# GpSimd takes the softmax's row maximum over four ranges by itself

## The chip, the core and the metric

The kernel runs on one core of a Trainium2 chip. The metric is the time of one execution on the device in microseconds (us). A core has five engines that run their own instruction streams and meet only at semaphores: TensorE (PE, matrix products), VectorE (DVE), ScalarE (ACT), GpSimd (POOL) and SyncE (SP, which here issues transfers). GpSimd issues transfers too.

## The reference

Two layers of a graph network on 4096 nodes with 512 features, each with a layer norm ahead of it and a residual. The first is attention with 8 heads over a dense mask `adj`; the second takes, for each node, the mean over its first 64 neighbours and passes it through a linear map.

```python
h = jnp.maximum(_layernorm(x), 0.0)
# layer 0: per head, q = h * 64 ** -0.5, k = x2, v
scores = jnp.einsum('hnd,hmd->hnm', q, k)
scores = jnp.where(adj > 0, scores, -9e15)
attn = jax.nn.softmax(scores, axis=-1)
x = x + jnp.einsum('hnm,hmd->hnd', attn, v)
# layer 1
h = jnp.maximum(_layernorm(x), 0.0)
x = x + _L1_gnn_ref(h, adj, W_nb, b_nb, W_line, b_line, 64)
```

The softmax needs the maximum of each row over 4096 columns before its exponentials. The change is about that maximum.

## The kernel before

The program has three parts: inputs and layer norm (to about 76 us), attention (to about 2400 us), and layer 1. Only attention is touched.

Attention goes in 128 *steps* (8 heads, 16 blocks of 256 rows), a step in 4 *cycles*, 512 cycles in all. A cycle treats two tiles of 32 rows. For each tile the 4096 columns are cut into four *ranges* of 1024, and the four ranges lie on the four quarters of the 128 partitions: partition 32 r + i holds row i in range r. So the maximum of a row is spread over four partitions, one in each quarter, and has to be brought together.

What the engines do for cycle n:

- TensorE makes the two tiles of scores into `ps` (L393), then the work of older cycles: transposes (L413), the products with the values (L446), a fold once in a step (L422).
- VectorE adds the mask to each tile and takes the maximum over the tile's columns in the same instruction (`masked`, L734). The maxima of the two tiles m = 0, 1 land in `cmax`, one value for each partition. Then it transposes the two tiles of cycle n-1 (L492), which it can do once ScalarE has made their exponentials. Between those two transposes it takes the maximum over the four ranges from `laid` into `top` and negates it (L495), once GpSimd has laid them side by side (`s_laid`).
- GpSimd waits for the two masked tiles (`s_msk`), copies the four quarters of `cmax` side by side into `laid` (L650, four copies), waits for `top`, and copies `top` into each of the four quarters of `nmax` (L655, four copies), which releases ScalarE (`s_max`).
- ScalarE makes the two exponentials of cycle n-1 with `nmax` as the bias (L535), each with a row sum into `rsum`.

Once in a step GpSimd also adds the row sums over the ranges in the same manner (four copies into `laid_sums`, L666, two additions, L670 and L674) and in the next cycle copies the result to four quarters (L686). Its order in a cycle is fixed by the code: the maximum, the sums if it is their cycle, and in the first 56 cycles two transfers that load the adjacency (L140), which wait until VectorE has converted an earlier half of a mask (L149). That conversion is VectorE's last work in each of the first 60 cycles.

The score memory `ps` holds two tiles, so TensorE can begin a tile's scores when VectorE has masked the tile two before it.

Of the kernel before, what the change touches and what calls it, by code (L numbers as in the profile page):

```python
# [10 lines left out]
ALU = mybir.AluOpType  # L11
# [3 lines left out]
P = 128  # L15
# [5 lines left out]
RB = 2  # L21
# [300 lines left out]
def attention(nc, ctx, c, adj, x2t, v, q_scr, mask_scr, att_scr, layer_1):  # L322
# [3 lines left out]
    def sb(name, shape, dt=F32):  # L326
        return ctx.enter_context(nc.sbuf_tensor(name, shape, dt))
# [15 lines left out]
    cmax = sb("cmax", [P, 2, 2])  # L343
    laid = sb("laid", [QT, RANGES, 2])
    top = sb("top", [QT, 2])
    laid_sums = sb("laid_sums", [QT, RANGES, TILES])
# [4 lines left out]
    rsum = sb("rsum", [P, 2, TILES])  # L351
# [31 lines left out]
    with nc.Block() as block:  # L383
# [85 lines left out]
        def _(dve):  # L469
            def cycle(p, k, converting=False):  # L470
                n, s, a, w, there = cycle_at(p, k, 0)
                if there:
# [7 lines left out]
                    for m in range(2):  # L480
# [4 lines left out]
                               mask[RB * a + b][:, j % TPB * TW:(j % TPB + 1) * TW], cmax[:, k % 2, m:m + 1])\  # L485
                            .then_inc(s_msk, 1)
                u, _, older, v, before = cycle_at(p, k, 1)
                for m in range(2):
# [4 lines left out]
                    if there and m == 0:  # L493
                        dve.wait_ge(s_laid, n + 1)
                        dve.tensor_reduce(top[:, :], laid[:, :, :].rearrange("p r m -> p m r"), AX.X, ALU.max,  # L495
                                          negate=True).then_inc(s_top, 1)
# [25 lines left out]
        def _(act):  # L522
            def cycle(p, k):
# [5 lines left out]
                if before:  # L529
                    act.wait_ge(s_max, u + 1)  # L530
                    if w == 0:
                        ge(act, s_sum, s - 1)
                    for m in range(2):
                        j = 2 * w + m
                        act.activation(pr[a][:, j, :], pr[a][:, j, :], ACT.Exp, bias=nmax[:, (k - 1) % 2, m:m + 1],  # L535
                                       accum_out=rsum[:, a, j:j + 1]).then_inc(s_exp, 1)
# [87 lines left out]
        def _(pool):  # L624
# [18 lines left out]
            def cycle(p, k):  # L643
# [5 lines left out]
                for r in range(RANGES):  # L649
                    last = pool.tensor_copy(laid[:, r, :], cmax[QT * r:QT * r + QT, k % 2, :])  # L650
                last.then_inc(s_laid, 1)
                pool.wait_ge(s_top, n + 1)
                passed(pool, s_pool_passed)
                for r in range(RANGES):
                    last = pool.tensor_copy(nmax[QT * r:QT * r + QT, k % 2, :], top[:, :])  # L655
                last.then_inc(s_max, 1)

            def add_ranges(p, k):
# [3 lines left out]
                if there and w == 0:  # L662
                    pool.wait_ge(s_exp, TILES * s + TILES)
                    passed(pool, s_pool_passed)
                    for r in range(RANGES):
                        last = pool.tensor_copy(laid_sums[:, r, :], rsum[QT * r:QT * r + QT, a, :])  # L666
# [3 lines left out]
                    pool.tensor_tensor(half_sums[:, :, :], laid_sums[:, 0:2, :], laid_sums[:, 2:4, :], ALU.add)\  # L670
# [520 lines left out]
```

## Time and profile before

| | us |
|---|---|
| median of 3 runs (3183.47 to 3185.67) | 3185.31 |
| the profiled execution's own time | 3185.55 |
| its span, first to last instruction | 3183.8 |

| engine | busy us | share of the span |
|---|---|---|
| TensorE, matrix products | 3004.6 | 94% |
| VectorE | 2846.0 | 89% |
| ScalarE | 1896.6 | 60% |
| GpSimd | 1156.6 | 36% |

The costliest groups of attention are VectorE's masked maxima (L734, 1024 of 1197 ns) and transposes (L492, 1024 of 962 ns), ScalarE's exponentials (L535, 1024 of 1142 ns), and TensorE's scores (L393). In a row of the timeline the first number is the start in us, the second the length, then engine, line, operation, and what is written and read. Square brackets give the time for which the engine stood idle before it, and what ended that. Rows of like instructions that follow each other are merged, with their count at the end; a merged row's length spans them all, so it holds the gaps between them.

### The profile page before, as it was taken

What the parts mean: (1) busy time and instruction counts of PE and PEld (TensorE: products, weight loads), DVE (VectorE), ACT (ScalarE), POOL (GpSimd) and SP (SyncE); (2) the same over time, 40 slices, a digit from 0 to 9 for tenths busy, and PEclk for the clock granted to TensorE, in tenths of its full rate; (3) what the DMA queues carried; (4) which work ended last, traced back from release to release, by engine and by line L of the source; (5) the groups of instructions that cost most, each with busy time, mean ns of one, the idle gap of its engine ahead of it and who ended that gap; (6) DMA issues with size and microseconds to landing.
All of it is one profiled execution on the core that took longest, in us unless ns stands there. A gap on an engine that the chain in (4) does not pass through costs nothing. (4 is left out here: it accounts for less than half of the span.)

```text
span 3183.8 us, 89444 instructions
## 1 busy us (share of the span) xinstructions
PE 3004.6 (94%) x30464; PEld 1555.5 (49%) x30464; DVE 2846.0 (89%) x4696; ACT 1896.6 (60%) x3128; POOL 1156.6 (36%) x5680
## 2 busy tenths in 40 slices
PE   3788899999999999999999999999997996999999
PEld 2233344444444444444444444444444442788887
DVE  5799999999999999999999999999995665899996
ACT  4455566666666666666666666666663222555553
POOL 1566644444444444444444434444441000111110
PEclk7899999999999999999999999999998998999999
DMA  9999954334443443343343434343332342888885
GB/s 266 233 209 207 208 188 158 131 132 159 136 137 122 162 137 135 129 146 133 130 158 132 135 127 158 132 136 136 135 105 72 106 115 74 178 178 183 179 181 123
DMA packets 361557, 477.65 MB, mean 150 GB/s; under 512 B 233552, under 2 KB 274512, under 8 KB 331600
## 3 DMA queue, kind: packets, MB, share of 16 engines
q1 hardware_dynamic: 280016, 389.61, 39.0%
q0 software_dynamic: 81280, 84.10, 14.4%
q8 instruction: 220, 3.60, 0.5%
q14 instruction: 41, 0.34, 0.0%
HBM read 406.32 MB, written 67.11 MB: 149 GB/s over the span
## 5 line engine op out<-in xcount | busy, mean ns | idle before, releaser
L535 ACT ACTIVATE pr<-pr,nmax 128x1024 f32<-128x1024 f32 x1024 | 1168.3, 1142 | 780.5 <-POOL nmax L655 780.5
L734 DVE CUSTOM_DVE_ANT_0 pr<-ps,mask 128x1024 f32<-128x1024 f32 x1024 | 1194.8, 1197 | 25.2 <-PE ps L393 25.1
L393 PE MATMUL ps<-k_st,q_st 64*32 64x512 f32 x16384 | 1035.0, 603 | 69.0 <-DVE cmax L734 48.5
L492 DVE STREAM_TRANSPOSE pr<-pr 128x768 f32<-128x768 f32 x1024 | 985.2, 962 | 1.6 <-ACT pr L535 1.6
L446 PE MATMUL po<-pr,v_st 128*64 128x256 f32 x6144 | 746.0, 385 | 4.8 <-DVE pr L492 4.8
L650 POOL COPY laid<-cmax 32x2 f32<-32x2 f32 x2048 | 359.9, 176 | 870.8 <-DVE cmax L734 798.1
L393 PEld LDWEIGHTS ps<-k_st,q_st 64*32 64x32 f32 x16384 | 241.4, 106 | 594.3 <-issue 593.1
L446 PEld LDWEIGHTS po<-pr,v_st 128*64 128x64 f32 x6144 | 411.2, 137 | 216.7 <-issue 31.9
L655 POOL COPY nmax<-top 32x2 f32<-32x2 f32 x2048 | 386.6, 189 | 242.7 <-DVE top L495 180.0
L1146 PE MATMUL p_o<-y_hi,keep_t 128*128 128x512 f32 x1024 | 400.4, 391 | 35.0 <-ACT keep_t L1104 35.0
L1146 PE MATMUL p_o<-y_lo,keep_t 128*128 128x512 f32 x1024 | 399.8, 390 | 0.0
L413 PEld LDWEIGHTS pt<-ident,pr 128*128 128x128 f32 x2048 | 220.4, 141 | 220.3 <-issue 201.6
L1059 DVE TENSOR_TENSOR_SCAN keep<-edge 128x4096 bf16<-128x4096 bf16 x32 | 278.1, 8691 | 37.1 <-DMA turned<-keep 14.1
L1125 POOL DMA_DIRECT2D weights<-mask_scr x128 | 70.4, 551 | 637.6 <-DVE keep L1067 366.0
L413 PE MATMUL pt<-ident,pr 128*128 128x128 f32 x2048 | 281.1, 280 | 3.2 <-ACT pr L535 3.2
L1104 ACT ACTIVATE keep_t<-turned 128x1024 fp32r<-128x1024 bf16 x128 | 136.1, 1063 | 208.5 <-PE p_o L1146 201.8
L542 ACT ACTIVATE pt_sb<-pt 128x1024 f32<-128x1024 f32 x256 | 256.5, 1002 | 1.6 <-PE pt L413 1.6
L446 PE MATMUL po<-pt_sb,v_st 128*64 128x256 f32 x2048 | 251.7, 387 | 3.5 <-issue 3.5
L1146 PEld LDWEIGHTS p_o<-y_hi,keep_t 128*128 128x128 f32 x1024 | 193.2, 189 | 76.5 <-ACT keep_t L1104 36.3
L957 PE MATMUL pl<-weights,ht 128*128 128x512 f32 x512 | 229.2, 601 | 0.0
L446 PEld LDWEIGHTS po<-pt_sb,v_st 128*64 128x64 f32 x2048 | 137.4, 137 | 166.8 <-ACT pt_sb L542 84.6
L1146 PEld LDWEIGHTS p_o<-y_lo,keep_t 128*128 128x128 f32 x1024 | 193.4, 189 | 40.3
(76 smaller groups left out, 1759.0 us busy)
## 6 DMA issues: line engine op xcount, KB each, us to landing
mask<-mask_scr SPq DMA_DIRECT2D x224, 1024.0 KB, 5.2
weights<-in_adj POOLq DMA_DIRECT2D x128, 256.0 KB, 10.7
mask_scr<-mask SPq DMA_DIRECT2D x64, 512.0 KB, 7.3
weights<-mask_scr POOLq DMA_DIRECT2D x128, 256.0 KB, 6.1
q_st<-q_scr SPq DMA_DIRECT2D x256, 64.0 KB, 4.5
q_scr<-qt SPq DMA_DIRECT2D x32, 256.0 KB, 5.6
k_st<-in_x2t POOLq DMA_DIRECT2D x16, 512.0 KB, 9.5
v_st<-in_v POOLq DMA_DIRECT2D x8, 1024.0 KB, 12.3
```

The source lines that it names most:

```text
L393: last = pe.matmul(ps[QT * r:QT * r + QT, m, half, :], q_st[dims, a, QT * j:QT * j + QT], c.k_st[e][dims, r, :], start=True, stop=True)
L413: last = pe.matmul(pt[:, m, y, :], pr[a][:, 2 * w - 2 + m, XW + y * P:XW + (y + 1) * P], c.ident[:, :], is_transpose=True, start=True, sto ...
L446: last = pe.matmul(po[half * DH:(half + 1) * DH, a, 0:ROWS], values[:, BK * w + x + half, :], moving, start=w == 0 and x == 0, stop=w == B ...
L492: dve.transpose(columns, columns).then_inc(s_xt, 1)
L535: act.activation(pr[a][:, j, :], pr[a][:, j, :], ACT.Exp, bias=nmax[:, (k - 1) % 2, m:m + 1], accum_out=rsum[:, a, j:j + 1]).then_inc(s_ex ...
L542: act.activation(pt_sb[:, a, 2 * w - 2:2 * w + 2, :, :], pt[:, :, :, :], ACT.Copy).then_inc(s_pt, 2)
L650: last = pool.tensor_copy(laid[:, r, :], cmax[QT * r:QT * r + QT, k % 2, :])
L655: last = pool.tensor_copy(nmax[QT * r:QT * r + QT, k % 2, :], top[:, :])
L734: return dve.tensor_tensor_reduce(out=out, in0=scores, in1=mask, scale=1.0, scalar=LOWEST, op0=ALU.add, op1=ALU.max, accum_out=top)
L957: last = pe.matmul(dst[:, b, :], ht[:, b, k, :], weights[:, n, k, :], start=k == 0, stop=k == KB - 1)
L1059: dve.tensor_tensor_scan(keep[:, b, :], edge[b][:, :], edge[b][:, :], -float(KEEP), ALU.add, ALU.min).then_inc(s_seen, 1)
L1146: last = pe.matmul(p_o[:, i, :], keep_t[:, g % 2, m, :], y[:, G * g + m, :], start=(g == 0 and m == 0 and s == 0), stop=(g == NG - 1 and m ...
```

## The change

GpSimd takes the maximum over the ranges itself, and VectorE's reduction is gone. `laid` disappears: `cmax` gets a place for each range, the masked maxima of all partitions land in place 0, and three copies bring the quarters 1 to 3 to places 1 to 3 of the first quarter. For each tile one instruction takes the maximum of places 0, 1 and 2, with places 1 and 2 as scalars of each partition, into `top`. Then for each tile and each quarter one instruction takes the maximum of `top` and place 3 (a scalar of each partition), multiplies by -1 and writes the quarter of `nmax`: eight instructions. `s_max` counts once for each tile, and ScalarE waits for it ahead of each exponential. The sums use `rsum` with a place for each range in the same way, with three copies instead of four.

```diff
-                    if there and m == 0:
-                        dve.wait_ge(s_laid, n + 1)
-                        dve.tensor_reduce(top[:, :], laid[:, :, :].rearrange("p r m -> p m r"), AX.X, ALU.max,
-                                          negate=True).then_inc(s_top, 1)
...
-                    act.wait_ge(s_max, u + 1)
...
+                        act.wait_ge(s_max, 2 * u + m + 1)
...
-                for r in range(RANGES):
-                    last = pool.tensor_copy(laid[:, r, :], cmax[QT * r:QT * r + QT, k % 2, :])
+                places = cmax[0:QT, k % 2, :, :]
+                for r in range(1, RANGES):
+                    last = pool.tensor_copy(places[:, r, :], cmax[QT * r:QT * r + QT, k % 2, 0, :])
                 last.then_inc(s_laid, 1)
+                pool.wait_ge(s_laid, n + 1)
+                passed(pool, s_pool_passed)
+                for m in range(2):
+                    last = pool.tensor_scalar(top[:, k % 2, m:m + 1], places[:, 0, m:m + 1], places[:, 1, m:m + 1],
+                                              places[:, 2, m:m + 1], ALU.max, ALU.max)
+                last.then_inc(s_top, 1)
                 pool.wait_ge(s_top, n + 1)
                 passed(pool, s_pool_passed)
-                for r in range(RANGES):
-                    last = pool.tensor_copy(nmax[QT * r:QT * r + QT, k % 2, :], top[:, :])
-                last.then_inc(s_max, 1)
+                for m in range(2):
+                    for r in range(RANGES):
+                        last = pool.tensor_scalar(nmax[QT * r:QT * r + QT, k % 2, m:m + 1], top[:, k % 2, m:m + 1],
+                                                  places[:, 3, m:m + 1], -1.0, ALU.max, ALU.mult)
+                    last.then_inc(s_max, 1)
...
-                    for r in range(RANGES):
-                        last = pool.tensor_copy(laid_sums[:, r, :], rsum[QT * r:QT * r + QT, a, :])
+                    for r in range(1, RANGES):
+                        last = pool.tensor_copy(rsum[0:QT, a, r, :], rsum[QT * r:QT * r + QT, a, 0, :])
```

GpSimd's queue in the cycle that holds the sums, in the stretch in which it also loads the adjacency (`weights` is the raw adjacency here). Before:

```order
L650 COPY laid<-cmax 32x2 [waits s_masked]
L650 COPY laid<-cmax 32x2 x3
L655 COPY nmax<-top 32x2 [waits s_top]
L655 COPY nmax<-top 32x2 x3
L666 COPY laid_sums<-rsum 32x8 [waits s_exp]
L666 COPY laid_sums<-rsum 32x8 x3
L670 TENSOR_TENSOR half_sums<-laid_sums 32x16 [waits s_laid_sums]
L674 TENSOR_TENSOR whole_sums<-half_sums 32x8 [waits s_half_sums]
L140 DMA weights<-in_adj 128x1x1024 [waits s_conv]
L140 DMA weights<-in_adj 128x1x1024
```

And the same place of the changed kernel:

```order
L646 COPY cmax<-cmax 32x2 [waits s_masked]
L646 COPY cmax<-cmax 32x2 x2
L651 TENSOR_SCALAR top<-cmax 32x1 [waits s_laid]
L651 TENSOR_SCALAR top<-cmax 32x1
L658 TENSOR_SCALAR nmax<-top,cmax 32x1 [waits s_top]
L658 TENSOR_SCALAR nmax<-top,cmax 32x1 x7
L670 COPY rsum<-rsum 32x8 [waits s_exp]
L670 COPY rsum<-rsum 32x8 x2
L674 TENSOR_TENSOR half_sums<-rsum 32x16 [waits s_laid_sums]
L678 TENSOR_TENSOR whole_sums<-half_sums 32x8 [waits s_half_sums]
L140 DMA weights<-in_adj 128x1x1024 [waits s_conv]
L140 DMA weights<-in_adj 128x1x1024
```

Eight copies have become three copies and ten scalar operations, `s_laid` and `s_top` are now both waits of GpSimd on itself, and the sums and the transfers stand behind them in the same queue as before.

VectorE's queue in one cycle of that stretch (the unnamed instruction from `ps` and `mask` is the masked maximum, and the one of `cmax` alone reads its result out). Before:

```order
L734 ISA pr1,cmax<-ps,mask3 128x1024 [waits s_qk]
L734 ISA cmax 128x1
L492 STREAM_TRANSPOSE pr1<-pr1 128x768 [waits s_exp]
L495 TENSOR_REDUCE top<-laid 32x2 [waits s_laid]
L492 STREAM_TRANSPOSE pr1<-pr1 128x768 [waits s_exp]
L149 TENSOR_SCALAR mask1<-weights 128x2048 [waits s_mask11,s_adj11,s_masked]
```

And of the changed kernel:

```order
L738 ISA pr0,cmax<-ps,mask0 128x1024 [waits s_qk]
L738 ISA cmax 128x1
L491 STREAM_TRANSPOSE pr0<-pr0 128x768 [waits s_exp] x2
L149 TENSOR_SCALAR mask2<-weights 128x2048 [waits s_mask21,s_adj01,s_masked]
L474 ISA
```

(`L474 ISA` prepares a register for the next cycle.) The two transposes now follow each other, and no instruction of VectorE waits for GpSimd's copies; it meets GpSimd only through ScalarE's exponentials and the sums.

## Rows read from the trace of the kernel before

**Rows 1.** The page: busy us of each engine, share, instructions.

```profile
PE 3004.6 (94%) x30464; PEld 1555.5 (49%) x30464; DVE 2846.0 (89%) x4696; ACT 1896.6 (60%) x3128; POOL 1156.6 (36%) x5680
```

**Rows 2.** Groups by line: form, count, busy us, mean ns of one, idle before.

```profile
L650 POOL COPY laid<-cmax 32x2 f32<-32x2 f32 x2048 | 359.9, 176 | 870.8 <-DVE cmax L734 798.1 <-issue 9.7
...
L535 ACT ACTIVATION_READ_ACCUMULATOR pr<-pr,nmax 128x1 f32 x1024 | 191.0, 187 | 0.0
...
L140 POOL DMA_DIRECT2D weights<-in_adj x128 | 86.1, 677 | 108.2 <-POOLq L198 42.6 <-DVE mask L149 36.6 <-DMA xs<-in_x 19.5
...
L670 POOL TENSOR_TENSOR half_sums<-laid_sums 32x16 f32<-32x16 f32 x128 | 27.0, 211 | 23.2 <-POOL laid_sums L666 23.2
...
L291 POOL TENSOR_SCALAR_AFFINE_SELECT side<-side 128x32 f32<-128x32 f32 x12 | 2.6, 213 | 1.7
...
L1181 POOL MEMSET const-float32-0.0<- 128x1 f32 x1 | 0.1, 99 | 0.4 <-issue 0.4
```

**Rows 3.** The reduction's line in three stretches: count, ns, first and last start.

```profile
L495 DVE TENSOR_REDUCE top<-laid x49: 148/149/150, 179.4 to 432.3; 32x2 f32<-32x8 f32 x49
...
L495 DVE TENSOR_REDUCE top<-laid x40: 148/149/150, 1064.3 to 1234.7; 32x2 f32<-32x8 f32 x40
...
L495 DVE TENSOR_REDUCE top<-laid x88: 148/149/151, 2020.6 to 2400.6; 32x2 f32<-32x8 f32 x88
```

**Rows 4.** Timeline of one steady cycle: VectorE, GpSimd and ScalarE.

```profile
1505.92 0.07 DVE L734 DVE_READ_ACCUMULATOR2_ANT cmax<- 128x1 f32 x1
1505.92 0.96 DVE L492 STREAM_TRANSPOSE pr<-pr 128x768 f32<-128x768 f32 x1
...
1506.16 0.83 POOL L650 COPY laid<-cmax 32x2 f32<-32x2 f32 x4 [2.33 <-DVE cmax L734]
1507.02 0.15 DVE L495 TENSOR_REDUCE top<-laid 32x2 f32<-32x8 f32 x1
1507.10 0.95 DVE L492 STREAM_TRANSPOSE pr<-pr 128x768 f32<-128x768 f32 x1
...
1507.34 0.83 POOL L655 COPY nmax<-top 32x2 f32<-32x2 f32 x4 [0.35 <-DVE top L495]
1507.99 1.17 DVE L734 CUSTOM_DVE_ANT_0 pr<-ps,mask 128x1024 f32<-128x1024 f32 x1
...
1508.20 1.15 ACT L535 ACTIVATE pr<-pr,nmax 128x1024 f32<-128x1024 f32 x1 [1.69 <-POOL nmax L655]
1508.22 0.84 POOL L666 COPY laid_sums<-rsum 32x8 f32<-32x8 f32 x4
...
1509.25 0.21 POOL L670 TENSOR_TENSOR half_sums<-laid_sums 32x16 f32<-32x16 f32 x1 [0.18 <-POOL laid_sums L666]
...
1509.63 0.19 POOL L674 TENSOR_TENSOR whole_sums<-half_sums 32x8 f32<-32x8 f32 x1 [0.18 <-POOL half_sums L670]
```

**Rows 5.** Timeline of TensorE over one step: blocks of scores.

```profile
709.95 2.12 PE L393 MATMUL ps<-k_st,q_st 64*32 64x512 f32 x32
...
714.91 1.95 PE L393 MATMUL ps<-k_st,q_st 64*32 64x512 f32 x32
...
727.43 2.09 PE L393 MATMUL ps<-k_st,q_st 64*32 64x512 f32 x32
```

**Rows 6.** Timeline in the stretch with conversions: GpSimd and VectorE.

```profile
302.54 1.35 POOL L655 COPY nmax<-top 32x2 f32<-32x2 f32 x4 [0.35 <-DVE top L495]
...
303.20 0.64 DVE L149 TENSOR_SCALAR mask<-weights 128x2048 bf16<-128x2048 bf16 x1
...
304.56 1.33 POOL L140 DMA_DIRECT2D weights<-in_adj  x2 [0.67 <-DVE mask L149]
...
313.38 0.15 DVE L495 TENSOR_REDUCE top<-laid 32x2 f32<-32x8 f32 x1 [1.38 <-POOL laid L650]
```

**Rows 7.** Waits from 180 to 430 us: total us, times, longest.

```profile
POOL laid L650 <- DVE cmax L734: 22.0, 35, 3.0
```

More of the change, by code:

```diff
@@ L342, in attention @@
     att_sb = sb("att_sb", [P, 2, RB, DH])
[L343 to L346, printed above, removed]
+    cmax = sb("cmax", [P, 2, RANGES, 2])
+    top = sb("top", [QT, 2, 2])
     half_sums = sb("half_sums", [QT, 2, TILES])
@@ L350, in attention @@
     nmax = sb("nmax", [P, 2, 2])
-    rsum = sb("rsum", [P, 2, TILES])
+    rsum = sb("rsum", [P, 2, RANGES, TILES])
     rden = sb("rden", [P, 2, RB])
@@ L484, in cycle @@
                         masked(dve, pr[a][:, j, :], ps[:, m, :, :].rearrange("p h c -> p (h c)"),
-                               mask[RB * a + b][:, j % TPB * TW:(j % TPB + 1) * TW], cmax[:, k % 2, m:m + 1])\
+                               mask[RB * a + b][:, j % TPB * TW:(j % TPB + 1) * TW], cmax[:, k % 2, 0, m:m + 1])\
                             .then_inc(s_msk, 1)
@@ L534, in cycle @@
                         j = 2 * w + m
+                        act.wait_ge(s_max, 2 * u + m + 1)
                         act.activation(pr[a][:, j, :], pr[a][:, j, :], ACT.Exp, bias=nmax[:, (k - 1) % 2, m:m + 1],
-                                       accum_out=rsum[:, a, j:j + 1]).then_inc(s_exp, 1)
+                                       accum_out=rsum[:, a, 0, j:j + 1]).then_inc(s_exp, 1)
                 u, s, a, w, turning = cycle_at(p, k, T_LAG)
@@ L669, in add_ranges @@
                     passed(pool, s_pool_passed)
-                    pool.tensor_tensor(half_sums[:, :, :], laid_sums[:, 0:2, :], laid_sums[:, 2:4, :], ALU.add)\
+                    pool.tensor_tensor(half_sums[:, :, :], rsum[0:QT, a, 0:2, :], rsum[0:QT, a, 2:4, :], ALU.add)\
                         .then_inc(s_half_sums, 1)
```

## The prediction

> **What bounds the kernel now.** I first read the page's busy line [rows 1]: TensorE is busy for 94% of the span and VectorE for 89%, GpSimd for 36%. That share of GpSimd is an average over stages that do not use it at all; the change lies in the attention stage alone, so the stage has to be read cycle by cycle. The sources view of the reduction that the change removes [rows 3] gives the pace, since there is one such reduction in each of the 512 cycles: in the stretch in which VectorE also converts the adjacency into masks, 49 reductions lie between 179.4 and 432.3 us, 48 cycles of 5.27 us, 21.1 us for a step of four. After that 40 reductions lie between 1064.3 and 1234.7 us, 39 cycles of 4.37 us, 17.5 us per step; the stretch from 432.3 to the last reduction at 2400.6 us holds the other 448 cycles, 112 such steps and a few stalls on loads.
>
> The timeline of one steady cycle [rows 4] shows who sets those 4.37 us. VectorE has no gap but one: the first transpose begins at 1505.92 and the second one only at 1507.10, 1.18 us later, while from the second to the next masked maximum it is 0.89 us (1507.10 to 1507.99). The 0.29 us between are the reduction and the wait ahead of it: GpSimd's four copies into `laid` run 1506.16 to 1506.99, and the reduction starts at 1507.02. So VectorE is the pacemaker, and in it 0.29 us of 4.37 belong to the maximum over the ranges. TensorE's timeline [rows 5] shows that it follows closely behind: in one step, 709.95 to 727.43 us = 17.48 us, one block of scores lasts 2.12 us (at 709.95) and another 1.95 us (at 714.91). The 0.17 us of difference, which comes once in a step, is TensorE waiting for VectorE inside the block; without it TensorE's own work is 17.31 us per step.
>
> **What the change removes.** The reduction on VectorE and its wait: 0.29 us in a cycle, 1.16 us in a step. VectorE alone would come down from 17.48 to 16.32 us per step. But TensorE needs 17.31, so of this only 0.17 us per step can reach the end: 112 steps x 0.17 = 19 us at most, 0.6% of the kernel. Also one of four copies into `laid` and one of four into `laid_sums` go.
>
> **What it adds.** GpSimd gets per cycle three copies, a wait on itself, two maxima with two scalars of each partition, another wait on itself, and eight operations with one such scalar and a constant. The order of instructions shows this, and that the eight stand ahead of the sums and of the adjacency DMAs on the same queue. Prices from rows: a copy of this size starts every 0.216 us when several follow each other (four take 0.82 to 0.83 us, each is 0.176 us long [rows 2, 4]); a wait of GpSimd on its own result costs 0.18 us [rows 4]. The scalar operation itself is in no row. From below it is the copy, 0.216 us. The nearest operations that do arithmetic are the sum of two tensors (0.211 us, 16 elements) and the affine select (0.213 us, 32 elements) [rows 2]; with the 0.04 us that lie between one copy's end and the next one's start they would come every 0.25 us. From above, if each scalar cost a further whole copy of 0.176 us, it would be 0.39 us with one and 0.57 with two. I take 0.24 us with one scalar and 0.27 us with two, near the arithmetic rows, and keep both ends for the range.
>
> At this price a cycle of GpSimd is: 0.05 pick-up (1508.17 to 1508.22 [rows 4]) + 0.61 for three copies + 0.18 + 0.50 for two maxima + 0.18 + 1.88 for the eight = 3.40 us. The sums add 0.05 + 0.61 + 0.18 + 0.21 + 0.18 + 0.19 = 1.42 us once in a step, and the four copies that spread them 0.87 us once.
>
> *Steady stretch.* A step is 4 x 3.40 + 1.42 + 0.87 = 15.9 us of the 17.5: GpSimd is 91% full and does not yet set the pace by its work. What counts is when its results come. From the end of the second masked maximum (1505.99) the first exponential now starts after 2.21 us (1508.20 [rows 4]). With the change the pick-up takes 0.17 us as now (1505.99 to 1506.16), and the first four of the eight are done after 0.17 + 0.61 + 0.18 + 0.50 + 0.18 + 0.92 = 2.56 us, the last after 3.52 us. The first exponential starts 0.4 us later than now, is 1.15 us long, and the second follows it without a gap since its maximum has come meanwhile; both are done before VectorE comes to their transposes, which are 4.4 and 5.3 us behind that masked maximum: the first at 2.6 + 1.15 + 0.19 = 3.9 us, the second 1.15 us later at 5.1 us (0.19 us is the read of the accumulator behind each exponential [rows 2]). So some 0.4 and 0.2 us of slack are left. In the cycle behind the sums GpSimd is late by 3.52 + 1.42 - 4.37 - 0.17 = 0.40 us, in the one behind the spreading by 0.40 + 3.52 + 0.87 - 4.54 = 0.25 us: these use up the slack of 0.2 us, and VectorE waits a few tenths, which it can make up out of the 0.29 us that it gained per cycle. I put the gain at half of what TensorE allows, 10 us; the bounds are 19 us gained and about 10 lost.
>
> *Stretch with conversions.* Here GpSimd also issues two adjacency DMAs in each cycle, 1.34 us together (0.67 each [rows 2, 6]), and the conversion on VectorE holds it up: the four copies to `nmax` take 1.35 us where a conversion (303.20 to 303.84) runs beside them, against 0.83 us elsewhere, 0.52 us more [rows 4, 6]. It is already the pacemaker at the step's boundary: VectorE's reduction waited 1.38 us for it there (313.38 [rows 6]). With the change a step takes it 4 x (3.40 + 0.52 + 1.34) = 21.0, and 1.42 + 0.87 for the sums, and once some 0.7 us ahead of the DMA behind a wait (the 0.67 us at 304.56 [rows 6] is the nearest row) = 24.0 us, against 21.1 us now: 2.9 us per step more. Behind the DMAs wait the next copies, behind them the exponentials, and for those VectorE's transposes, then its conversion, for which the next DMAs wait: nothing hides it. In 12 steps (48 cycles [rows 3]) this is 35 us lost. The first two steps are held by loads and I leave them out.
>
> Sum, on the profiled execution (3185.55 us; span 3183.8; median of the runs 3185.31, so no correction): 3185.55 - 10 + 35 = about 3211 us.
>
> **A rule beside this.** The Trainium skill, page "GPSIMD Engine Reference", section "Performance pitfalls for Q7 kernels", states that each read command costs about 102 cycles and does not overlap with the one before; at the 1.2 GHz of its section "Specifications" that is an estimate of 85 ns for each scalar. No row here shows such an operand; that the sum of two tensors is hardly longer than a copy of one [rows 2] speaks against it. By the rule a cycle has twelve scalars more to read (two twice, eight once), 1.0 us, and the kernel would end near 3400 us. The third rival has its own price from rows.
>
> **Rivals.**
> 1. *The scalars are free.* Operations at the copy's 0.216 us: a GpSimd cycle is 3.10 us, the steady gain is the full 19 us, and the stretch with conversions costs 22.8 - 21.1 = 1.7 us per step, 20 us. Result 3187 us. For it: two input tensors cost no more than one. Against: the operation has more to fetch than the copy. Chance 0.20.
> 2. *Faster.* The same price, and the stretch with conversions is not paced by GpSimd, because VectorE no longer waits for it at the step's boundary but only through the exponentials, which have slack. For it: in a window of 250 us there, 35 of GpSimd's pick-ups still waited for VectorE, 22 us in all [rows 7], so it has room; and the 0.52 us need not fall on it once it runs later than the conversion. Then some 5 us are lost there against 19 gained: 3171 us, say 3170. Against: 22.8 us of work do not fit in 21.1. It decides below 0.20 us per operation. Chance 0.15.
> 3. *Each scalar is fetched by its own round trip.* A copy (reads and writes) lasts 0.176 us, a memset (writes only) 0.10 us [rows 2]: a read is worth 0.076 us. Then 0.29 us with one and 0.37 with two scalars, a cycle 4.02 us, a steady step 4 x 4.02 + 2.29 = 18.4 us against 17.5: GpSimd sets the pace, 0.9 x 112 = 100 us, and with the waits between it and VectorE up to twice that; with conversions 26.5 against 21.1, 65 us. Result 3350 to 3450, say 3390 us. From 0.28 us per operation on, the step no longer fits. Chance 0.30.
>
> **How the numbers follow.** Forecast 3211 us with chance 0.35, its own range 3192 to 3250; rivals 0.20, 0.15 and 0.30 at 3187, 3170 and 3390. A difference of 0.2%, 6.4 us, is about what a measurement of this kernel can tell from none. Faster by more: all of rival 2 and a little of 1, 0.17. Within: most of rival 1, 0.16. Slower: the forecast, rival 3 and the rest, 0.67. The range 3172 to 3440 us leaves out the better half of rival 2, the tail of 3 and the upper bound of 0.39 and 0.57 us (some 700 us more), together under 0.2.
>
> **What would show it.** The mean start-to-start of GpSimd's scalar operations decides among the cases: 0.22, 0.24 to 0.26, or 0.29 and more. In the steady stretch the second transpose must follow the first after 0.89 us, blocks of scores must all last 1.95 us, and the step 17.3 to 17.5 us; if VectorE waits for exponentials there, the chain is too long. In the stretch to 432 us the step should grow to about 24 us with no wait of GpSimd for VectorE's maximum left. I am wrong if that stretch does not lengthen, if the scalar operation costs much other than 0.25 us, or if the steady step falls below 17.3 us.

## The result and the profile of the kernel after

The changed kernel takes 3639.67 us in the median of four runs (3638.08 to 3653.91), against 3184.39 us for the kernel before on the same chip: ratio 1.143 [1.1406, 1.1455], 455 us slower (the execution that was profiled took 3653.91 us, so its rows hold some 14 us more). The forecast was 3211 us with a range of 3172 to 3440 us. The direction was right, the size was not, and the range does not hold the time.

The busy line of the page of after (busy us of each engine, share of the span, instructions) answers to [rows 1]; the two groups below it are VectorE's transposes and the new operations of GpSimd, with count, busy us, mean ns of one and the idle time ahead of them:

```profile
PE 3098.3 (85%) x30464; PEld 1566.2 (43%) x30464; DVE 2853.6 (78%) x4184; ACT 1952.7 (53%) x3128; POOL 2196.8 (60%) x8112
...
L491 DVE STREAM_TRANSPOSE pr<-pr 128x768 f32<-128x768 f32 x1024 | 1000.9, 978 | 552.3 <-ACT pr L530 551.9
L658 POOL TENSOR_SCALAR nmax<-top,cmax 32x1 f32<-32x1 f32 x4096 | 1153.6, 282 | 379.2 <-POOL top L651 105.3
```

GpSimd's busy time has grown from 1156.6 to 2196.8 us, by 1040 us, and more than that (1153.6 us) is the one new line of 4096 operations that write `nmax`. VectorE's busy time is unchanged to 8 us, but it now stands idle for 552 us ahead of its transposes, waiting for exponentials. The page of before has 1.6 us there:

```profile
L492 DVE STREAM_TRANSPOSE pr<-pr 128x768 f32<-128x768 f32 x1024 | 985.2, 962 | 1.6 <-ACT pr L535 1.6
```

The engine that sets the pace of the attention stage has changed, although its busy share is only 60%: that share is again an average over stages in which GpSimd has nothing to do.

The pace of a step is read where the sums are spread, four copies into `den` once in a step, in the sources view of two stretches of after (count, ns, first and last start):

```profile
L690 POOL COPY den<-whole_sums x52: 176/180/183, 154.8 to 496.2; 32x2 f32<-32x2 f32 x52
...
L690 POOL COPY den<-whole_sums x84: 177/179/183, 644.0 to 1061.3; 32x2 f32<-32x2 f32 x84
```

The first row holds 13 steps, so 12 from the first to the last, and the last copy of a step starts 0.65 us after the first: (496.2 - 0.65 - 154.8) / 12 = 28.4 us per step while adjacency is converted, where before it was 21.1. The second gives (1061.3 - 0.65 - 644.0) / 20 = 20.8 us, where before it was 17.5 [rows 3]. The whole loss lies here. The 14th step after the first begins at 517.4 us instead of 417.5, 99.9 us later; of these 12 x 7.27 = 87 us come from the stretch with conversions, 9.4 from what lies ahead of it and 3.3 from the step behind it. From there to the last step it takes 2356.9 us instead of 1988.6, 368.3 us more: 113 steps by about 3.25 us. The two together, 468.2 us, are the difference of the two spans (3651.9 - 3183.8 = 468.1); the last part of the kernel did not change.

The timeline of a steady cycle of after, the answer to [rows 4] (start, length, engine, line, operation; brackets: idle time before and its releaser):

```profile
1500.76 0.61 POOL L646 COPY cmax<-cmax 32x2 f32<-32x2 f32 x3
...
1501.58 0.69 POOL L651 TENSOR_SCALAR top<-cmax 32x1 f32<-32x1 f32 x2 [0.21 <-POOL cmax L646]
...
1502.48 2.79 POOL L658 TENSOR_SCALAR nmax<-top,cmax 32x1 f32<-32x1 f32 x8 [0.21 <-POOL top L651]
...
1503.86 1.15 ACT L530 ACTIVATE pr<-pr,nmax 128x1024 f32<-128x1024 f32 x1 [2.79 <-POOL nmax L658]
...
1505.14 0.98 DVE L491 STREAM_TRANSPOSE pr<-pr 128x768 f32<-128x768 f32 x1 [0.79 <-ACT pr L530]
...
1505.33 0.61 POOL L646 COPY cmax<-cmax 32x2 f32<-32x2 f32 x3
...
1506.57 0.98 DVE L491 STREAM_TRANSPOSE pr<-pr 128x768 f32<-128x768 f32 x1 [0.46 <-ACT pr L530]
```

GpSimd goes round without a gap other than its waits for its own results: from the first copy at 1500.76 to the next one at 1505.33 are 4.57 us, and 2.79 of them are the eight operations. It never waits for VectorE here; both transposes wait for exponentials, and the first exponential for GpSimd. Four such cycles, with 1.43 us for the sums and 0.89 us for the spreading, are 4 x 4.57 + 2.32 = 20.6 us: the measured step to 0.2 us. In the 500 us from 1500 on, which are 24 steps, GpSimd waited for VectorE's maxima 12 times and 4.5 us in all, which is that rest. The kernel after is bound by GpSimd's plain work.

In the stretch with conversions (timeline of after, GpSimd and one row of VectorE) the same holds, which answers to [rows 6]:

```profile
299.60 1.06 POOL L646 COPY cmax<-cmax 32x2 f32<-32x2 f32 x3
...
305.97 0.61 POOL L646 COPY cmax<-cmax 32x2 f32<-32x2 f32 x3
306.80 0.65 DVE L149 TENSOR_SCALAR mask<-weights 128x2048 bf16<-128x2048 bf16 x1
306.81 1.24 POOL L651 TENSOR_SCALAR top<-cmax 32x1 f32<-32x1 f32 x2 [0.23 <-POOL cmax L646]
308.26 2.79 POOL L658 TENSOR_SCALAR nmax<-top,cmax 32x1 f32<-32x1 f32 x8 [0.21 <-POOL top L651]
310.99 1.39 POOL L140 DMA_DIRECT2D weights<-in_adj  x2
312.43 0.61 POOL L646 COPY cmax<-cmax 32x2 f32<-32x2 f32 x3
...
319.63 1.67 POOL L140 DMA_DIRECT2D weights<-in_adj  x2 [0.68 <-issue]
```

A cycle there is 6.46 us (305.97 to 312.43): the 4.57, the two transfers, and some 0.5 us that a conversion running beside it adds, here to the two maxima (1.24 against 0.69 us). The four cycles of a step differ: in one the conversion falls on the three copies (1.06 against 0.61 us), in one on nothing of GpSimd's, and behind the sums GpSimd stands idle for some 0.6 us ahead of the transfer. So 4 x 6.46 + 2.32 = 28.2 us is only near the measured 28.4.

### The profile page after: what moved, and what is told of

Read it like the earlier page. It is cut to its first block and busy times, and to the rows that moved or that the text cites. A ratio compares the mean times of both kernels' runs of the same rounds, so it can differ in the third digit from the quotient of the medians.

```text
span 3651.9 us, 91822 instructions
## 1 busy us (share of the span) xinstructions
PE 3098.3 (85%) x30464; PEld 1566.2 (43%) x30464; DVE 2853.6 (78%) x4184; ACT 1952.7 (53%) x3128; POOL 2196.8 (60%) x8112
## 5 line engine op out<-in xcount | busy, mean ns | idle before, releaser
L491 DVE STREAM_TRANSPOSE pr<-pr 128x768 f32<-128x768 f32 x1024 | 1000.9, 978 | 552.3 <-ACT pr L530 551.9
L658 POOL TENSOR_SCALAR nmax<-top,cmax 32x1 f32<-32x1 f32 x4096 | 1153.6, 282 | 379.2 <-POOL top L651 105.3
L392 PE MATMUL ps<-k_st,q_st 64*32 64x512 f32 x16384 | 1074.9, 606 | 204.3 <-DVE cmax L738 177.5
L738 DVE CUSTOM_DVE_ANT_0 pr<-ps,mask 128x1024 f32<-128x1024 f32 x1024 | 1198.9, 1205 | 21.7 <-PE ps L392 21.7
L445 PE MATMUL po<-pr,v_st 128*64 128x256 f32 x6144 | 762.5, 391 | 0.2
L445 PEld LDWEIGHTS po<-pr,v_st 128*64 128x64 f32 x6144 | 420.1, 140 | 220.7 <-issue 46.3
L412 PE MATMUL pt<-ident,pr 128*128 128x128 f32 x2048 | 290.4, 287 | 247.5 <-ACT pr L530 240.9
L651 POOL TENSOR_SCALAR top<-cmax 32x1 f32<-32x1 f32 x1024 | 370.7, 366 | 113.1 <-POOL cmax L646 112.9
L412 PEld LDWEIGHTS pt<-ident,pr 128*128 128x128 f32 x2048 | 227.8, 144 | 486.3 <-ACT pr L530 419.3
L646 POOL COPY cmax<-cmax 32x2 f32<-32x2 f32 x1536 | 278.7, 181 | 93.6 <-DVE cmax L738 22.9
```

What stands on the lines that cost most here:

```text
L392: last = pe.matmul(ps[QT * r:QT * r + QT, m, half, :], q_st[dims, a, QT * j:QT * j + QT], c.k_st[e][dims, r, :], start=True, stop=True)
L412: last = pe.matmul(pt[:, m, y, :], pr[a][:, 2 * w - 2 + m, XW + y * P:XW + (y + 1) * P], c.ident[:, :], is_transpose=True, start=True, sto ...
L445: last = pe.matmul(po[half * DH:(half + 1) * DH, a, 0:ROWS], values[:, BK * w + x + half, :], moving, start=w == 0 and x == 0, stop=w == B ...
L491: dve.transpose(columns, columns).then_inc(s_xt, 1)
L646: last = pool.tensor_copy(places[:, r, :], cmax[QT * r:QT * r + QT, k % 2, 0, :])
L651: last = pool.tensor_scalar(top[:, k % 2, m:m + 1], places[:, 0, m:m + 1], places[:, 1, m:m + 1], places[:, 2, m:m + 1], ALU.max, ALU.max)
```

## The experiments

Theory after the result: the scalars of each partition are dear, and GpSimd's work sets the pace. Rivals: any operation of this form is dear, whatever its operands; the number of operations and the length of the chain count, not their kind; the lengthened chain to the exponentials sets the pace, not the work.

**One scalar less.** The eight operations take a constant in the place of the fourth range's maximum.

```diff
                         last = pool.tensor_scalar(nmax[QT * r:QT * r + QT, k % 2, m:m + 1], top[:, k % 2, m:m + 1],
-                                                  places[:, 3, m:m + 1], -1.0, ALU.max, ALU.mult)
+                                                  8.0, -1.0, ALU.max, ALU.mult)
```

> The eight operations that write nmax take a constant (8.0) in place of the scalar of each partition, so the fourth range's maximum is left out of the shift; all else is the changed kernel. Theory A, the fetch of the scalar operand is what makes them dear: their start-to-start falls from 0.358 us to the copy's 0.216, a cycle of GpSimd from 4.56 us to 3.46, a steady step to 17.3 to 17.7 us, the time to 3200 to 3240 us. Theory B, the scalar operation costs that much whatever its scalars are: 0.35 us each, a steady step of 21 us as in the changed kernel, 3630 to 3650 us.

Measured: 3390.33 us, ratio 1.0638 [1.0616, 1.0661]; so 249 us of the 455 are gone with one operand, at the same number of instructions. That excludes the theory of the form alone, but the other range is missed too: it took the operation without the scalar at the copy's 0.216 us.

**One scalar more.** The factor -1 comes from memory as a scalar of each partition.

```diff
+    minus = sb("minus", [QT, 1])
...
-                                                  places[:, 3, m:m + 1], -1.0, ALU.max, ALU.mult)
+                                                  places[:, 3, m:m + 1], minus[:, 0:1], ALU.max, ALU.mult)
...
+            pool.memset(minus[:, :], -1.0).then_inc(s_minus, 1)
```

> The factor -1 of the same eight operations comes as a second scalar of each partition instead of a constant. Theory A: each scalar costs its own fetch, 0.07 to 0.14 us more for each of the eight, start-to-start 0.43 to 0.50 us, a step 2.3 to 4.5 us longer, 3900 to 4200 us. Theory B: 0.35 us as before, 3630 to 3650 us.

Measured: 3955.63 us, 1.2418 [1.2391, 1.2444]. The timelines of the two kernels show the eight operations in a steady cycle, first the kernel with a constant:

```profile
1505.56 2.10 POOL L658 TENSOR_SCALAR nmax<-top 32x1 f32<-32x1 f32 x8 [0.20 <-POOL top L651]
```

and the kernel with two scalars:

```profile
1501.69 3.42 POOL L660 TENSOR_SCALAR nmax<-top,cmax,minus 32x1 f32<-32x1 f32 x8 [0.21 <-POOL top L653]
```

A merged row of eight holds seven spacings from start to start and one length. With the mean lengths of the three kernels (206, 282 and 356 ns) the start-to-start times are (2.10 - 0.21) / 7 = 0.271, (2.79 - 0.28) / 7 = 0.358 and (3.42 - 0.36) / 7 = 0.439 us, for no scalar, one and two. So the first scalar costs 0.087 us and the second 0.081, and the operation with constants alone 0.055 us more than the copy's 0.216 [rows 4]. The form of the operation is the smaller part, the scalars the larger. The kernel with two scalars also confirms that work sets the pace: its cycle is 4.57 - 2.79 + 3.42 = 5.20 us, a step 4 x 5.20 + 2.32 = 23.1 us, and 23.2 were measured.

The kernel with a constant does not follow its work alone: 4 x 3.88 + 2.32 = 17.8 us per step, but 18.75 were measured. What holds it comes with the next kernel.

**Few scalar operations.** One operation for each tile makes the negated maximum, and four plain copies carry it to the quarters, as before the change.

```diff
+    whole = sb("whole", [QT, 2, 2])
...
                 for m in range(2):
-                    for r in range(RANGES):
-                        last = pool.tensor_scalar(nmax[QT * r:QT * r + QT, k % 2, m:m + 1], top[:, k % 2, m:m + 1],
-                                                  places[:, 3, m:m + 1], -1.0, ALU.max, ALU.mult)
-                    last.then_inc(s_max, 1)
+                    last = pool.tensor_scalar(whole[:, k % 2, m:m + 1], top[:, k % 2, m:m + 1],
+                                              places[:, 3, m:m + 1], -1.0, ALU.max, ALU.mult)
+                last.then_inc(s_whole, 1)
+                pool.wait_ge(s_whole, n + 1)
+                passed(pool, s_pool_passed)
+                for r in range(RANGES):
+                    last = pool.tensor_copy(nmax[QT * r:QT * r + QT, k % 2, :], whole[:, k % 2, :])
+                last.then_inc(s_max, 2)
```

> Only two operations (one for each tile) take in the fourth range and negate, into a small tile; after a further wait of GpSimd on itself four copies spread it to the quarters, as in the kernel before. Four scalar operations in a cycle instead of ten. Work of GpSimd in a cycle 0.05 + 0.61 + 0.21 + 0.69 + 0.21 + 0.69 + 0.21 + 0.83 = 3.50 us, near the 3.40 us that the forecast assumed. If GpSimd's work is what sets the pace: a steady step 16.3 us of work, no longer binding, 17.3 to 17.6 us; the stretch with conversions 24.4 us per step; together 3200 to 3235 us. If the length of the chain to the exponentials sets the pace (first exponential 3.5 us behind the maximum, against 2.2 before), a steady step of 18.5 us or more, 3300 us or more.

Measured: 3314.09 us, 1.0396 [1.0373, 1.0419], which is the case of the chain and not of the work. Here GpSimd's work fits well: a cycle is 0.05 + 0.61 + 0.21 + 0.69 + 0.20 + 0.54 + 0.17 + 0.83 = 3.30 us, a step 15.5. Yet the steady step takes 18.3 us, 0.8 more than before. The timeline of a steady stretch of this kernel shows why:

```profile
1067.85 1.22 DVE L744 CUSTOM_DVE_ANT_0 pr<-ps,mask 128x1024 f32<-128x1024 f32 x1
...
1069.24 0.61 POOL L648 COPY cmax<-cmax 32x2 f32<-32x2 f32 x3 [1.52 <-DVE cmax L744]
...
1070.06 0.69 POOL L653 TENSOR_SCALAR top<-cmax 32x1 f32<-32x1 f32 x2 [0.21 <-POOL cmax L648]
...
1070.95 0.54 POOL L659 TENSOR_SCALAR whole<-top,cmax 32x1 f32<-32x1 f32 x2 [0.20 <-POOL top L653]
...
1071.67 0.83 POOL L665 COPY nmax<-whole 32x2 f32<-32x2 f32 x4 [0.17 <-POOL whole L659]
...
1072.53 1.15 ACT L532 ACTIVATE pr<-pr,nmax 128x1024 f32<-128x1024 f32 x1 [1.09 <-POOL nmax L665]
...
1073.68 1.13 ACT L532 ACTIVATE pr<-pr,nmax 128x1024 f32<-128x1024 f32 x1
...
1074.94 0.98 DVE L493 STREAM_TRANSPOSE pr<-pr 128x768 f32<-128x768 f32 x1 [0.16 <-ACT pr L532]
...
1076.96 1.22 DVE L744 CUSTOM_DVE_ANT_0 pr<-ps,mask 128x1024 f32<-128x1024 f32 x1
```

GpSimd stands idle for 1.52 us, and VectorE waits for an exponential too: a loop through all three. The second masked maximum ends at 1069.07; the chain on GpSimd ends with the first exponential's start at 1072.53, 3.46 us later; two exponentials and the second transpose follow, then the two masked maxima of the cycle after next, the second of which ends at 1078.18. The loop is 9.11 us for two cycles, 4.56 us for one, 18.2 us for a step: the measured pace. Before the change the chain was 2.21 us [rows 4] and the loop 9.11 - 3.46 + 2.21 = 7.86, or 3.93 us for a cycle, hidden behind VectorE's 4.37. The loop without the chain is 9.11 - 3.46 = 5.65 us, so it becomes the bound when the chain is longer than 2 x 4.37 - 5.65 = 3.09 us. In the kernel with a constant the same loop gives 8.6 us for two cycles (its second exponential can begin about 4.1 us after the masked maximum: 4.1 + 1.15 + 0.17 + 0.89 + 2.27), where GpSimd's work is 2 x 3.88 = 7.8: the two cycles without sums together take the loop's time, those with the sums or the spreading take GpSimd's 5.31 and 4.77 us, in all 18.7. Its waits view from 1500 to 2000 us (total us, times, longest) agrees: in 24 of some 27 steps GpSimd waits 0.9 us for VectorE's maximum, and 17.8 + 0.9 = 18.7.

```profile
POOL cmax L646 <- DVE cmax L738: 21.4, 24, 0.9
```

**No maximum at all.** `nmax` is a constant, set once; of the maximum over the ranges GpSimd does one copy in a cycle, which stands in for its place in the order.

```diff
-                for r in range(1, RANGES):
-                    last = pool.tensor_copy(places[:, r, :], cmax[QT * r:QT * r + QT, k % 2, 0, :])
...
-                    last.then_inc(s_max, 1)
+                pool.tensor_copy(places[:, 1, :], cmax[QT:2 * QT, k % 2, 0, :]).then_inc(s_max, 2)
...
+            pool.memset(nmax[:, :, :], -8.0).then_inc(s_top, 1)
```

> No maximum over the ranges at all: nmax holds -8.0 throughout, GpSimd does one copy in a cycle and releases ScalarE, VectorE has no reduction. If TensorE caps the steady stretch at 17.3 us per step as read from its blocks, 19 us are won there, and with conversions VectorE's own 18.9 us per step win about 2 us in each of 14 steps: 3130 to 3150 us. If what VectorE saves passes on to the end (16.3 us per step), 3040 us or less.

Measured: 3121.59 us, 0.9797 [0.9777, 0.9817], a little under the expected 3130. The sources view of this kernel, copies into `den` as above:

```profile
L675 POOL COPY den<-whole_sums x52: 175/178/183, 143.5 to 366.5; 32x2 f32<-32x2 f32 x52
...
L675 POOL COPY den<-whole_sums x84: 175/179/182, 488.8 to 835.5; 32x2 f32<-32x2 f32 x84
```

A steady step is (835.5 - 0.65 - 488.8) / 20 = 17.30 us, a step with conversions (366.5 - 0.65 - 143.5) / 12 = 18.5. So the whole maximum over the ranges, but for the one copy that is left, is worth 2% of this kernel, and a change to it alone can hardly win more: in the steady stretch what is left is TensorE's 17.3 us.

**Work alone, at the old place.** To tell the number of operations from their kind, the kernel before got copies from `top` into a spare buffer that nothing reads, three or eight, ahead of the copies to `nmax`.

```diff
+    spare = sb("spare", [QT, 8, 2])
...
                 pool.wait_ge(s_top, n + 1)
                 passed(pool, s_pool_passed)
+                for r in range(3):
+                    pool.tensor_copy(spare[:, r, :], top[:, :])
```

With three:

> The kernel before, with three further copies of GpSimd between its wait for top and the copies to nmax, so 0.65 us more in the chain from the masked maxima to the exponentials and in GpSimd's work. Theory L: a loop of two cycles sets the steady pace as soon as it is longer than two cycles: chain to the first exponential (2.21 us before, here 2.86) + two exponentials 2.30 + 0.17 + the second transpose 0.89 + two masked maxima 2.27 = 8.49 us, 4.25 for a cycle, still under VectorE's 4.37: a steady step stays at 17.4 to 17.6 us. Theory W, GpSimd's work alone counts: 4 x 2.70 + 2.5 = 13.3 us, also no change. Theory D, what is added to the chain is paid each time: 20.1 us. With conversions some 2 to 3 us more per step by all of them; 3205 to 3230 us by L and W, 3500 by D.

With eight (`range(8)`):

> The same with eight further copies, 1.73 us. Theory L: the loop is 9.57 us, 4.79 for a cycle, a steady step 19.1 us; with conversions some 7 us more per step; 3440 to 3480 us. Theory W: work 4 x 3.78 + 2.5 = 17.6 us, a steady step 17.6 us, 3290 to 3310 us. Theory D: 24.4 us per step, over 4000 us.

Measured: three 3194.73 us, 1.0026 [1.0012, 1.004]; eight 3251.26 us, 1.02 [1.0178, 1.0223]. The eight missed their expectation, because the dose was smaller than meant. The timeline of the kernel with eight:

```profile
1065.45 1.02 POOL L656 COPY spare<-top 32x2 f32<-32x2 f32 x8 [0.35 <-DVE top L496]
1066.24 1.19 DVE L737 CUSTOM_DVE_ANT_0 pr<-ps,mask 128x1024 f32<-128x1024 f32 x1
1066.42 0.83 POOL L658 COPY nmax<-top 32x2 f32<-32x2 f32 x4
```

Eight copies took 1.02 us where 8 x 0.216 = 1.73 us were meant: (1.02 - 0.18) / 7 = 0.12 us from start to start. These copies read and write the same quarter of the partitions; of those that come every 0.216 us all but the first of four go from one quarter to another. At this dose the chain is 2.21 + 0.97 = 3.18 us, just over the 3.09 us at which the loop takes over: (5.65 + 3.18) x 2 = 17.7 us for a step, measured 17.9; and with three copies, some 0.4 us, it stays under: measured 17.5, no change there. The 0.3% that the three cost lie for the most part in the stretch with conversions, 21.7 against 21.1 us per step.

**The same dose across quarters.** The eight spare copies write the other quarters.

```diff
-    spare = sb("spare", [QT, 8, 2])
+    spare = sb("spare", [P, 8, 2])
...
-                    pool.tensor_copy(spare[:, r, :], top[:, :])
+                    pool.tensor_copy(spare[QT * (r % 3 + 1):QT * (r % 3 + 2), r, :], top[:, :])
```

> The eight further copies again, but each writes to another quarter of the partitions instead of the first, as the copies to nmax do. In the run with copies inside the first quarter they came every 0.12 us and added 0.97 us to the chain; if crossing the quarters is what makes a copy 0.216 us, these eight take 1.7 us. Theory L: chain 2.21 + 1.73 = 3.94 us, loop 3.94 + 2.30 + 0.17 + 0.89 + 2.27 = 9.57 us for two cycles, a steady step of 19.1 us and 3390 to 3440 us in all. Theory W: GpSimd's work 4 x 3.78 + 2.5 = 17.6 us, a steady step 17.6 us, 3250 to 3290 us.

Measured: 3595.65 us, 1.1285 [1.1267, 1.1304], far beyond what was expected: in time it is close to the kernel after, with plain copies alone. The timeline of this kernel:

```profile
1073.07 0.15 DVE L496 TENSOR_REDUCE top<-laid 32x2 f32<-32x8 f32 x1 [0.15 <-POOL laid L651]
...
1073.38 1.71 POOL L656 COPY spare<-top 32x2 f32<-32x2 f32 x8 [0.35 <-DVE top L496]
...
1075.13 0.83 POOL L658 COPY nmax<-top 32x2 f32<-32x2 f32 x4
...
1075.99 1.15 ACT L536 ACTIVATE pr<-pr,nmax 128x1024 f32<-128x1024 f32 x1 [2.06 <-POOL nmax L658]
...
1077.27 0.98 DVE L493 STREAM_TRANSPOSE pr<-pr 128x768 f32<-128x768 f32 x1 [0.90 <-ACT pr L536]
1078.17 0.11 DVE L496 TENSOR_REDUCE top<-laid 32x2 f32<-32x8 f32 x1
```

The price is confirmed: 8 copies in 1.71 us, 0.22 us from start to start. (Each of the eight also writes another quarter than the one before it, so this run does not tell the crossing from that change.) What was missed is a shorter loop that the kernel before holds and after does not: VectorE's reduction stands behind the first transpose in its queue, and that transpose waits for the exponential which the reduction of the cycle before released. From reduction to reduction are 1078.17 - 1073.07 = 5.10 us, one cycle: 20.4 us for a step, measured 20.6. The loop of two cycles alone would have given (5.65 + 2.21 + 1.71) x 2 = 19.1 us.

**Parts of the change by themselves.** Two places of the change were tried on the kernel before: the sums with three copies, with a place for each range in `rsum`; and that with the maximum's three copies into places of `cmax`, the reduction staying with VectorE.

```diff
-    rsum = sb("rsum", [P, 2, TILES])
+    rsum = sb("rsum", [P, 2, RANGES, TILES])
...
-                    for r in range(RANGES):
-                        last = pool.tensor_copy(laid_sums[:, r, :], rsum[QT * r:QT * r + QT, a, :])
+                    for r in range(1, RANGES):
+                        last = pool.tensor_copy(rsum[0:QT, a, r, :], rsum[QT * r:QT * r + QT, a, 0, :])
```

> The kernel before with one part of the change alone: the row sums are laid side by side with three copies instead of four. 0.2 us of GpSimd's work less in a step. In the steady stretch GpSimd waits for VectorE anyway: no change. At the step's boundary with conversions, where VectorE waits for GpSimd, up to 0.2 us in each of 14 steps: 3182 to 3186 us.

```diff
-                for r in range(RANGES):
-                    last = pool.tensor_copy(laid[:, r, :], cmax[QT * r:QT * r + QT, k % 2, :])
+                for r in range(1, RANGES):
+                    last = pool.tensor_copy(cmax[0:QT, k % 2, r, :], cmax[QT * r:QT * r + QT, k % 2, 0, :])
...
-                        dve.tensor_reduce(top[:, :], laid[:, :, :].rearrange("p r m -> p m r"), AX.X, ALU.max,
+                        dve.tensor_reduce(top[:, :], cmax[0:QT, k % 2, :, :].rearrange("p r m -> p m r"), AX.X, ALU.max,
```

> The kernel before (VectorE keeps its reduction), but the maxima are laid side by side with three copies, since the first quarter's are written in place, and the sums likewise. laid is complete 0.22 us sooner, which is about the wait of VectorE ahead of its reduction. If VectorE's wait sets the steady pace and TensorE caps it at 17.30 us per step, as the run without any maximum showed, a steady step of 17.30 to 17.35 us and some 15 to 20 us won there; with conversions the wait goes too, about 1 us in each of 14 steps; 3150 to 3170 us. If TensorE set the pace already, no change in the steady stretch, 3170 to 3180 us.

Measured: the sums alone 3186.08 us, 0.9997 [0.9983, 1.0011], nothing; both together 3149.69 us, 0.988 [0.9857, 0.9902], faster than either kernel of this case. The timeline and the sources view of the kernel with both:

```profile
1063.64 0.61 POOL L648 COPY cmax<-cmax 32x2 f32<-32x2 f32 x3 [0.88 <-DVE cmax L732]
1064.30 0.13 DVE L493 TENSOR_REDUCE top<-cmax 32x2 f32<-32x8 f32 x1
1064.36 0.96 DVE L490 STREAM_TRANSPOSE pr<-pr 128x768 f32<-128x768 f32 x1
...
1065.52 1.23 DVE L732 CUSTOM_DVE_ANT_0 pr<-ps,mask 128x1024 f32<-128x1024 f32 x1 [0.20 <-PE ps L391]
...
L684 POOL COPY den<-whole_sums x84: 175/178/182, 510.5 to 857.2; 32x2 f32<-32x2 f32 x84
```

With one copy less ahead of it the reduction does not wait for `laid` any more (0.61 us of copies end before VectorE's first transpose does), VectorE's cycle is shorter, and now VectorE waits for TensorE's scores (0.20 us): the step is 17.30 us, TensorE's own. With conversions a step is 20.0 instead of 21.1 us. This is 1.2 of the 2% that the whole maximum is worth, and it needs no arithmetic on GpSimd.

**Transfers ahead of the sums.** In that kernel the adjacency transfers were put ahead of the sums in GpSimd's queue.

```diff
                     cycle(p, k)
-                    add_ranges(p, k)
-                    spread_sums(p, k)
...
                         adjacency(t, PRE_MASKS + k // 2, k % 2)
+                    add_ranges(p, k)
+                    spread_sums(p, k)
```

> The version with three copies, and in the stretch with conversions the two adjacency transfers of a cycle stand ahead of the row sums instead of behind them. If the 0.6 us that GpSimd loses between the last sum and the transfer is the loss at the step's boundary, it goes: 0.5 us in each of 14 steps, 3138 to 3146 us. If the wait for VectorE's conversion (0.67 us), which the sums now cover, comes up in its place, no change: 3146 to 3154 us.

Measured: 3160.05 us, 0.9921 [0.9906, 0.9936], above both expected ranges and worse than without it: 20.6 instead of 20.0 us per step with conversions, the steady step the same 17.30. The timeline of this kernel has GpSimd waiting for the conversion with the sums now queued behind that wait:

```profile
308.45 1.33 POOL L140 DMA_DIRECT2D weights<-in_adj  x2 [0.77 <-DVE mask L149]
309.83 0.62 POOL L664 COPY rsum<-rsum 32x8 f32<-32x8 f32 x3
```

The sums filled time in which the transfer had to wait anyway.

All steps side by side, in us, each from the copies into `den` as above:

| kernel | with conversions | steady | what sets the steady step |
|---|---|---|---|
| before | 21.1 | 17.5 | VectorE, closely followed by TensorE |
| after | 28.4 | 20.8 | GpSimd's work |
| one scalar less | 25.8 | 18.75 | GpSimd's work in two cycles, the loop in two |
| one scalar more | 30.9 | 23.2 | GpSimd's work |
| few scalar operations | 23.6 | 18.3 | the loop of two cycles |
| no maximum | 18.5 | 17.3 | TensorE |
| three, eight spare copies | 21.7, 22.8 | 17.5, 17.9 | VectorE; the loop of two cycles |
| eight across quarters | 25.4 | 20.6 | the loop of one cycle |
| three copies, reduction on VectorE | 20.0 | 17.3 | TensorE |
| the same, transfers first | 20.6 | 17.3 | TensorE |

## Why the prediction was right and wrong

**The step that failed: the price of the scalar operation.** The prediction took 0.24 us with one scalar and 0.27 with two, "near the arithmetic rows". Measured are 0.358 us for the operation with one scalar that writes another quarter, and for the two maxima inside the first quarter 0.345 us (two in 0.69, one of them 0.35 long). In a cycle that is 8 x 0.118 + 2 x 0.075 = 1.1 us, with 0.03 more for each of two waits on the own result (0.21 measured, 0.18 forecast): 3.40 becomes 4.56, and 4.57 were measured. Times four, the steady step goes from the forecast 15.9 to 20.6 us and over the 17.5 that there were. Nearly all of the miss hangs on this: the forecast's own sum with 4.57 in the place of 3.40 gives 28.7 us with conversions, and 20.6 in the steady stretch, where 28.4 and 20.8 were measured; in all 3185.55 + 12 x 7.6 + 112 x 3.1 = about 3625 us, of the 3653.91 of the profiled execution. The forecast gain of 10 us in the steady stretch became a loss of some 370 there.

**Why it was mis-sized.** The argument went by the sum of two tensors, 0.211 us long against 0.176 for a copy [rows 2]: a second operand costs only 0.035 us. That holds for a second tensor, and says nothing of a scalar of each partition. The operation with constants alone is 206 ns long, just like that sum; each scalar then adds 76 and 74 ns to its length, and 87 and 81 ns to the start of the next. The bound from above, a whole copy for each scalar (0.39 and 0.57 us), stood in the prediction and held the measured price, but was given little chance and was left out of the range.

**The rule that was argued away.** The prediction cited the Trainium skill, page "GPSIMD Engine Reference", section "Performance pitfalls for Q7 kernels", by which read commands, where a kernel issues many small ones, do not overlap and cost about 102 cycles each, an estimate of 85 ns at the clock of its section "Specifications". The runs' 87 and 81 ns for the first and the second scalar lie close to that; that a scalar is fetched by such a command no run shows. The row that was held against the rule did not contain such an operand. And the 3400 us that the prediction gave it come out only if the scalars are put on the copy's price, 3.10 + 1.02 = 4.12 us for a cycle. On the forecast's own price they make 3.40 + 1.02 = 4.42 us, a steady step of 20.0 us, one with conversions of 28.1, and about 3550 us in all.

**Rival 3 was nearest and missed the size.** Each scalar does cost a time of its own, and GpSimd does set the pace; that this time is a round trip is not shown. It took 0.076 us for a read, from the copy and the memset [rows 2], and measured are 0.081 to 0.087; but it put this on 0.216 us, the copy's price, where the operation with constants costs 0.271. Its 4.02 us for a cycle should have been 4.57, its 18.4 us 20.6. Once the cycle no longer fits, an error of 0.55 us in it is 2.2 us in a step and about 250 us in 113 steps, about the distance between its 3390 and the measured 3640. Rivals 1 and 2 fell with the price.

**What held.** TensorE's cap of 17.31 us, read from the 0.17 us between two blocks of scores [rows 5], was met at 17.30 in three kernels. That TensorE lets through only 0.17 us per step of what VectorE saves shows in the kernel without the reduction and in the one with three copies: both have the same steady step. The stretch with conversions is paced by GpSimd, with two transfers and what a conversion beside it adds on top (0.54 us on the maxima, 0.52 forecast), and GpSimd no longer waits there for VectorE's maximum. The signs named for a chain that is too long, both transposes waiting for exponentials, are in the rows of after, and so is its sign of being wrong, a scalar operation far from 0.25 us.

**What stays open.** The forecast said that at 3.40 us of work a step would be hidden and even win some 10 us. No kernel ran at just that price with the two tiles released one after the other. The nearest two do not speak for it: at 3.88 us the step was 18.75, and at 3.30 us, with both tiles released at the end, 18.3, both above the 17.5 of before. The prediction measured the slack of the exponentials against VectorE's next transpose, and did not close the loop from there to the next maximum; by the loop, a first exponential 2.6 us after the masked maximum, as forecast, gives 4.1 us for a cycle and would have fitted, so whether the 10 us would have come is not settled.

## What to carry to other kernels

Price an operand by its kind: on GpSimd a small operation is nearly all fixed cost (four copies of eight elements took 0.84 us, four of two elements 0.83 [rows 4]), and each scalar of each partition adds 0.08 to 0.09 us to it. Here eight tiny operations with a scalar were dearer than one operation for each tile and a few copies, and both were dearer than a reduction that VectorE fits between two of its own instructions. Before an engine with a low busy share is given work, write down its cycle in the stage that sets the time, close the loops that run through it, and ask from which price it becomes the bound; where the unknown price lies near that point, the upper bound belongs in the range. And look at what the change does by the way: one copy less ahead of a reduction gave 1.2%, while the idea itself cost 14%.

## What the runs showed of the hardware

Not expected was how cleanly the cost of a small GpSimd operation (32 partitions, one or two elements each) adds up, from start to start: 0.12 us for a copy inside one quarter of the partitions, 0.096 us more in the rows that go from one quarter to another (0.216), 0.055 us for an operation with two constants instead of the copy, 0.087 and 0.081 us for a first and a second scalar of each partition. Inside one quarter the same prices fit: 0.12 + 0.055 + 0.087 = 0.26 us for one scalar, where the kernel with few scalar operations has 0.27 (two in 0.54), and 0.34 for two, where 0.345 were measured. A row's length does not tell the two copies apart: both are 0.18 us long, and only the row that merges several of them tells how soon the next one starts. A wait of GpSimd on its own result was 0.17 to 0.18 us where a copy or a sum waited, and 0.20 to 0.21 us where a scalar operation did. What exactly the 0.096 us are paid for stays open: in every row with 0.216 us the copies also change the quarter that they read or write from one to the next, and no run crosses quarters without such a change.
